# A fused four-layer graph network: the recurrence's 72 steps as one written-out list, and the convolution's first two tiles in another sequence

## What was changed

The loop and its register arithmetic go; all 72 steps stand in one list, in another order (the last ones in the same order), and the banks of a gate are waited for by the count of their last reader. In the convolution four instead of three weight blocks are transposed ahead of the first tile and the other three within its first two turns. All seven are copied before the first mix. The first tile's copy of mixed and its product come one turn earlier, ahead of the second tile's mix, and the second tile is split in two halves.

```diff
-            pOut, pPick, pTurn = BANK[0:2], BANK[2], BANK[3:8] + BANK[6:8]
-            AT_ONCE = 3
+            pOut, pPick, pTurn = BANK[0:2], BANK[2], BANK[3:8] + BANK[3:5]
+            AT_ONCE = 4
...
-                    if t < 3:
-                        for part in ((3,), (4, 5), (6,))[t]:
+                    if t < 2:
+                        for part in ((4,), (5, 6))[t]:
                             turn_weights(part)
...
                 def take_before(t, s, j, at):
                     if t == 0:
                         take(3)
+                        take(4)
                 def take_after(t, s, j, at):
                     if t == 0:
-                        take(4)
-                    if t == 1:
                         take(5)
                         take(6)
...
                 def low(t, s, j, at):
+                    if t == 1:
+                        for q, (ready, done) in enumerate(((first_hi, first_lo), (hi_done, lo_done))):
...
-                return [(2, apply0), (3, add_bias), (5, apply1), (2, low), (2, first_bias), (3, pick)]
+                return [(2, apply0), (3, add_bias), (5, apply1), (2, low), (2, first_bias), (1, pick)]
...
                 def first_mix(t, s, j, at):
                     if t == 0:
-                        pe.wait_ge(weights_sb, 3)
+                        pe.wait_ge(weights_sb, PARTS)
...
-                    if t:
+                    if t == 1:
+                        pe.wait_ge(first_lo, 2)
+                        mix_rows(t, s, range(2))
+                        pe.wait_ge(lo_done, 2)
+                        mix_rows(t, s, range(2, TB))
+                    elif t:
...
-                return [(4, product), (3, mix), (2, first_mix), (0, turn)]
+                return [(4, product), (3, first_product), (3, mix), (2, first_mix), (0, turn)]
...
-                return [(6, apply1), (0, norm_y), (5, root1), (3, copy_mixed), (2, high), (1, root0), (1, first_high)]
+                return [(6, apply1), (0, norm_y), (2, first_mixed), (5, root1), (3, copy_mixed), (2, high), (1, root0), (1, first_high)]
...
-            HEAD = [(0, k, 0, 0) for k in range(4)]
-            LOOP_TURNS = 3
-            LOOP = [(1, 0, 0, 2), (0, 4, 0, 4), (1, 1, 0, 2), (0, 5, 0, 4), (1, 0, 1, 2), (0, 6, 0, 4), (1, 1, 1, 2), (0, 7, 0, 4)]
-            REST = [(pi, k, step, 0) for pi, k, step in (
-                (1, 6, 0), (2, 0, 0), (1, 7, 0), (2, 1, 0), (1, 6, 1), (2, 0, 1), (2, 2, 0), (1, 7, 1),
...
+            ORDER = [
+                (0, 0, 0), (0, 1, 0), (0, 2, 0), (0, 3, 0), (0, 11, 0), (1, 0, 0), (0, 6, 0), (1, 1, 0),
+                (0, 10, 0), (0, 5, 0), (1, 0, 1), (0, 7, 0), (1, 5, 0), (0, 9, 0), (1, 1, 1), (0, 8, 0),
+                (1, 3, 0), (0, 4, 0), (1, 5, 1), (1, 4, 0), (2, 0, 0), (1, 3, 1), (1, 2, 0), (2, 1, 0),
+                (1, 4, 1), (0, 12, 0), (0, 15, 0), (2, 0, 1), (1, 2, 1), (0, 13, 0), (2, 4, 0), (2, 0, 2),
+                (2, 1, 1), (0, 14, 0), (2, 2, 0), (2, 4, 1), (2, 1, 2), (1, 6, 0), (2, 2, 1), (1, 7, 0),
...
-            def over(eng, visit, flush):
-                        if not last:
-                            flush(ts)
-                    if turns > 1:
-                        with eng.Fori(0, turns) as it:
-                            turn(it)
...
+            def over(visit):
+
+                for n in range(TAIL):
+                    visit(STEPS[n], STEPS[n - 1] if n else None)
+                return STEPS[TAIL - 1:]
...
-                            pe.wait_ge(gate_sb, ts.g - (len(prev.gates) if prev else 3) - (len(ts.gates) - 1 - j))
+                    for g in ts.gates:
+                        if BANK_READ[ts.n, g]:
+                            pe.wait_ge(gate_sb, BANK_READ[ts.n, g])
```

More of the change, by code:

```diff
@@ L746, in turn_weights @@
                     if part >= 5:
-                        pe.wait_ge(weights_sb, part - 1)
+                        pe.wait_ge(weights_sb, part - 4)
                     for g in range(4):
@@ L790, in on_act @@
                 act.copy(picked_rows[:, :, :], pPick[:, 0:EC * P].rearrange("p (c n) -> p c n", c=EC)).then_inc(picked_sb, 1)
-                for part in range(AT_ONCE - 1):
+                for part in range(2):
                     take(part)
@@ L794, in on_act @@
                 act.activation(aff2[:, 0:1], mv2[:, 1:2], ACT.Sqrt, bias=eps[:, 0:1]).then_inc(root_done, 1)
-                take(AT_ONCE - 1)
+                take(2)
                 def take_before(t, s, j, at):
@@ L872, in low @@
                         return
+                    if t == 1:
+                        for q, (ready, done) in enumerate(((first_hi, first_lo), (hi_done, lo_done))):
+                            half = slice(2 * q, 2 * q + 2)
+                            pool.wait_ge(ready, 2)
+                            pool.tensor_tensor(x1_lo[:, s, half, :], x1[:, s, half, :], x1_hi[:, s, half, :].bitcast(F32),
+                                               ALU.subtract).then_inc(done, 1)
+                        return
                     pool.wait_ge(hi_done, t + 1)
@@ L938, in mix_rows, with first_product, product_rows @@
                         pe.matmul(pMx[b][:, 0:3 * P], x1_lo[:, s, b, :], splitT_hi[:, :, :], start=False, stop=True).then_inc(mx_done, 1)
+                def first_product(t, s, j, at):
+                    if t == 0:
+                        pe.wait_ge(w_in, 16 * 5)
+                        product_rows(t, s)
                 def product(t, s, j, at):
+                    if t:
+                        product_rows(t, s)
+                def product_rows(t, s):
                     if late(t):
                         pe.wait_ge(z1_done, t - 1)
[L943 to L947, removed]
                     for b in range(TB):
@@ L973, in high @@
                         return
+                    if t == 1:
+                        act.wait_ge(x1_done, TB + 2)
+                        act.copy(x1_hi[:, s, 0:2, :], x1[:, s, 0:2, :]).then_inc(first_hi, 1)
+                        act.wait_ge(x1_done, TB + TB)
+                        act.copy(x1_hi[:, s, 2:TB, :], x1[:, s, 2:TB, :]).then_inc(hi_done, 1)
+                        return
                     act.wait_ge(x1_done, TB * t + TB)
@@ L980, in root0, with first_mixed, mixed_rows @@
                     n0.root(act, t, s)
+                def first_mixed(t, s, j, at):
+                    if t == 0:
+                        mixed_rows(t, s)
                 def copy_mixed(t, s, j, at):
+                    if t:
+                        mixed_rows(t, s)
+                def mixed_rows(t, s):
                     for b in range(TB):
@@ L1181, in recurrence @@
             TILES_G = [w // tw for w, tw in zip(WINDOWS, TILE_W)]
-            HEAD = [(0, k, 0, 0) for k in range(4)]
-            LOOP_TURNS = 3
-            LOOP = [(1, 0, 0, 2), (0, 4, 0, 4), (1, 1, 0, 2), (0, 5, 0, 4), (1, 0, 1, 2), (0, 6, 0, 4), (1, 1, 1, 2), (0, 7, 0, 4)]
-            REST = [(pi, k, step, 0) for pi, k, step in (
[6 rows of a table removed]
-            PLAN = [(1, HEAD), (LOOP_TURNS, LOOP), (1, REST)]
-            N_STEPS = len(HEAD) + LOOP_TURNS * len(LOOP) + len(REST)
+            ORDER = [
[9 rows of a table added]
+            N_STEPS = len(ORDER)
             TAIL = N_STEPS - LAST_STEPS
             ONE_SET = TAIL + 1
-            PLACE = {(pi, k): 2 * pi + k % 2 for part in (HEAD, LOOP) for pi, k, _, _ in part}
-            free = [4, 5, 0, 2, 1, 3]
-            for pi, k, step, _ in REST:
+            PLACE, free = {}, list(range(PLACES))
+            for pi, k, step in ORDER:
                 if step == 0:
@@ L1209, in recurrence @@
                     free.append(PLACE[pi, k])
-            ORDER = [(pi, k + more * it, step) for turns, part in PLAN for it in range(turns) for pi, k, step, more in part]
             def gates(step):
@@ L1230, in recurrence, with __init__ @@
             class TileStep:
[L1233 to L1240, removed]
+                def __init__(self, n, g, l):
+                    self.n, self.g, self.l = n, g, l
+                    self.pi, self.k, self.step = ORDER[n]
+                    self.group, self.part = divmod(self.k, TILES_G[self.pi])
+                    self.gates = gates(self.step)
+                    self.needs = behind(*ORDER[n])
+                    self.slot, self.place = n % 2, PLACE[self.pi, self.k]
+                    self.banks = pG[1] if n >= ONE_SET else pG[self.slot]
+                    self.fresh = n < 2
+                    self.ends = self.step == self.pi
                 def windows(self, H):
@@ new lines, in recurrence @@
+            STEPS, BANK_READ, reads = [], {}, {}
+            for n in range(N_STEPS):
+                ts = TileStep(n, STEPS[-1].g + len(STEPS[-1].gates) if n else 0, STEPS[-1].l + (STEPS[-1].step > 0) if n else 0)
+                STEPS.append(ts)
+                for q, g in enumerate(ts.gates):
+                    bank = ts.slot if n < ONE_SET else 1, g
```

(24 more changed lines are left out.)

## The computation

```python
x = _layernorm(x + _L0_gnn_ref(x, adj, ...))   # two products, batch norms
x = _layernorm(x + _L1_gnn_ref(x, W, adj, bias))   # convolution: 3 products with parts of adj
x = _layernorm(x + _L2_gnn_ref(x, adj, ...))   # two graph products, then the recurrence
x = _layernorm(x + _L3_gnn_ref(x, ...))        # attention over 256 edges
# in _L2_gnn_ref:
for p in range(1, MAX_SKIP + 1):
    nw = Tv // p
    wins = h[:, :nw * p, :].reshape(Bv * nw, p, Hd)
    last = _lstm_last(Wih[p - 1], Whh[p - 1], bih[p - 1], bhh[p - 1], wins)
    idx = jnp.arange(nw) * p + (p - 1)
    h = h.at[:, idx, :].set(last.reshape(Bv, nw, Hd))
# x is 64 x 128 x 128, float32
```

## Where the time went without the edit

| what | value |
|---|---|
| time, median of 3 runs | 648.96 us (648.95 to 652.49) |
| profiled execution, its own time | 647.98 us |
| its span | 646.2 us |
| busy: TensorE, VectorE, ScalarE, GpSimd | 604.8, 517.2, 475.0, 258.0 us |
| recurrence's matmuls (L1334) | 229.7 to 493.8 us, 1188 of them |
| gate activation of ScalarE (L1344), mean of 252 | 635 ns |
| matmuls in 280 to 290 us, TensorE busy 10.00 us, clock 1.00 | 45 |

### Its profile

The page is one execution under the profiler, slowest core; times in us unless marked ns, Lnnn a source line. Parts: engine busy times, 40 slices in busy tenths (PEclk is TensorE's granted clock), DMA queues, the critical chain, the costliest instruction groups (busy, mean ns, idle before and its releaser), DMA issues.

```text
span 646.2 us, 11623 instructions
## 1 busy us (share of the span) xinstructions
PE 604.8 (94%) x3806; PEld 521.7 (81%) x3806; DVE 517.2 (80%) x1371; ACT 475.0 (74%) x869; POOL 258.0 (40%) x330
## 2 busy tenths in 40 slices
PE   7999969999999989898989999999997899999994
PEld 6884469999989967676779999887776787778894
DVE  4997868888678857877878888877798997858995
ACT  3888768888764577778777786766578899756765
POOL 3225329989580014434442333333465675300000
PEclk9999989999999999989999999999998999999998
DMA  5443011210000000000000000000000000001222
GB/s 147 132 125 83 1 49 51 59 56 18 2 2 1 1 1 2 1 0 0 0 0 1 2 2 1 0 2 2 0 0 2 3 6 14 4 6 58 66 66 82
DMA packets 32782, 16.90 MB, mean 26 GB/s; under 512 B 1964, under 2 KB 32728, under 8 KB 32728
## 3 DMA queue, kind: packets, MB, share of 16 engines
q1 hardware_dynamic: 31672, 15.69, 8.3%
q10 hardware_dynamic: 1056, 0.52, 0.3%
HBM read 11.76 MB, written 4.46 MB: 25 GB/s over the span
## 4 chain that ended last, share of the span: by engine, by line
PE 73%; DVE 13%; ACT 6%; issue 4%; POOL 1%; SPq 1%; DMA 1%; DVEq 0%; ACTq 0%; POOLq 0%
PE banks L1334 27%; PE banks L951 7%; PE banks L741 4%; PE banks L1644 3%; DVE G L1383 3%; PE banks L608 3%; PE banks L1112 2%; PE banks L1657 2%; PE banks L1102 2%; PE banks L1515 2%; PE banks L1526 2%; DVE S_c L1405 2%; PE banks L1084 2%; PE banks L936 2%; PE banks L937 2%
## 5 line engine op out<-in xcount | busy, mean ns | idle before, releaser
L1344 ACT ACTIVATE G<-banks,lstm_b 128x512 f32<-128x512 f32 (+1 forms) x252 | 154.7, 635 | 56.2 <-PE banks L1334 46.3
L1334 PE MATMUL banks<-T_hi,WT_hi 128*128 128x512 f32 (+2 forms) x252 | 96.3, 382 | 12.4 <-POOL T_lo L1306 10.1
L1306 POOL TENSOR_TENSOR T_lo<-G,T_hi 128x512 f32 (+2 forms) x36 | 49.2, 1366 | 116.9 <-DVE T_hi L1386 116.9
L1334 PE MATMUL banks<-T_hi,WT_lo 128*128 128x512 f32 (+2 forms) x252 | 95.4, 379 | 0.0
L1334 PE MATMUL banks<-T_lo,WT_hi 128*128 128x512 f32 (+2 forms) x252 | 95.4, 378 | 0.0
L1309 POOL TENSOR_TENSOR S_lo<-G,S_hi 128x512 fp32r<-128x512 f32 (+1 forms) x36 | 45.5, 1264 | 75.2 <-DVE S_hi L1388 75.2
L1334 PEld LDWEIGHTS banks<-T_hi,WT_hi 128*128 128x128 f32 x252 | 48.2, 191 | 22.5 <-issue 9.0
L1383 DVE TENSOR_TENSOR G<-G 128x512 f32<-128x512 f32 (+1 forms) x72 | 47.2, 655 | 15.1 <-ACT G L1350 14.3
L120 DVE BATCH_NORM_STATS2 n_st<-z 128x6 f32<-128x128 f32 x256 | 55.9, 282 | 2.2
L1334 PEld LDWEIGHTS banks<-T_hi,WT_lo 128*128 128x128 f32 x252 | 48.4, 192 | 8.6
L1334 PEld LDWEIGHTS banks<-T_lo,WT_hi 128*128 128x128 f32 x252 | 48.3, 192 | 7.6
(11 more groups left out here) (245 smaller groups left out, 1592.8 us busy)
## 6 DMA issues: line engine op xcount, KB each, us to landing
xs_c<-in_x_dram SPq DMA_DIRECT2D x16, 256.0 KB, 2.7
out_dram<-os_ SPq DMA_DIRECT2D x16, 256.0 KB, 2.3
xs_a<-in_x_dram SPq DMA_DIRECT2D x14, 256.0 KB, 2.8
Wn<-in_L_gnn_Wih_dram SPq DMA_DIRECT2D x4, 256.0 KB, 3.6
score_rows<-sT SPq DMA_DIRECT2D x64, 4.0 KB
Wn<-in_L_gnn_Whh_dram SPq DMA_DIRECT2D x3, 256.0 KB, 5.0
xs_a<-in_x_dram ACTq DMA_DIRECT2D x2, 256.0 KB, 3.8
eT<-score_rows SPq DMA_DIRECT2D x2, 128.0 KB, 1.9
```

What stands on the lines that cost most here:

```text
L1306: pool.tensor_tensor(ts.windows(H_lo), h.rearrange("p (w b) -> p w b", b=GB), ts.windows(H_hi).bitcast(F32), ALU.subtract).then_inc(lo_don ...
L1334: ins = pe.matmul(cols(ts.banks[g], ts), w, h, start=(i == 0), stop=(i == len(parts) - 1))
L1344: act.activation(cols(G[:, ts.slot, g, :], ts), cols(ts.banks[g], ts), ACT.Tanh if g == G_ else ACT.Sigmoid, bias=lstm_b[:, 4 * ts.pi + g: ...
```

## On the chip

Faster: a run takes 1.2% less time than it did.

The changed kernel takes 641.27 us (median of 4; 641.07 to 643.25) against 648.96 us before; the ratio is 0.9878 with a 95% interval of 0.9845 to 0.9912, so it is 7.7 us faster. The profiled execution has a span of 639.5 us against 646.2 us, 6.7 us less. By stages that is: the start 0.84 us longer (the convolution's first yT_c begins at 83.25 instead of 82.41 us, in code that wasn't touched; in the seven further kernels with the new convolution it begins between 82.38 and 83.90 us, so this is spread from run to run), the convolution 1.5 us shorter, the recurrence 8.1 us shorter, and what stands behind it 1.9 us longer.

A forecast was written before the change was run, and what follows sets the result against it. TensorE should bound the recurrence but loses 14.5 of 86.7 us; 14.5 - 3 - 2 = 9.5 us off there, 1.5 us in the convolution: 649 - 9.5 - 1.5 = 638 us, 8 times in 10 between 630 and 644.

The forecast's parts named there:

- TensorE loses about 14.5 us in the looped part, and nothing is to be gained behind it: Recurrence, 241.3 to 328 us: 325 matmuls need 72 of 86.7 us, about 14.5 us lost; behind the loop TensorE is full.
- Branches and flushes are among the causes: Recurrence loop: 9.0 us of TensorE's instruction supply in four pieces fits the turns; each turn's flush empties ScalarE and VectorE.
- More steps between a result and its reader: Recurrence: four or more steps between result and reader, against 7.3 us of waits for T_lo made only just before.
- Heavy steps mixed among light ones: Recurrence: the new order mixes heavy steps (24 matmuls) with light ones (9); no size of its own.
- The new order begins with ten light steps, six more than before, which at 2.5 us each on ScalarE lose 3 us: Recurrence's start: a light step takes ScalarE 2.5 us against 2.0 us of matmuls; six more lose about 3 us.
- The 2 us left for later gaps: Recurrence after the first ten steps: VectorE, ScalarE and TensorE nearly level, so 2 us of the gain were left for gaps.
- The convolution gives 1.5 us: Convolution: the first product fills TensorE's wait at 91.74 to 93.1 us, weight transposes move into idle time; 1.5 us off.

## Afterwards

### Why the prediction was mostly right, and where it was wrong

The main cause of the 7.7 us is the new order of the steps, not the removal of the loop. With the former order written out in the same list, without loop and flush, the kernel took 0.9978 of the time before; with the new order 0.9878. The recurrence, from its first to its last matmul of T_hi with WT_hi, took 262.9 us before, 264.0 us in the former order as a list, and 254.8 us in the new one. Of these 8.1 us 6.5 us arise ahead of the last 21 steps, which stand alike in both lists; 1.5 us arise in the last two steps, where the clock was low before; no run ties those to the change. In the new order TensorE stands shorter at a step whose input isn't ready (T_lo: 7.3 us before, 1.9 us after, in 229.7 to 328 us), its granted clock stays full (mean 0.97 before and 1.00 after in 229 to 340 us), and less of the time it is starved by light steps (a tile's first, of 9 matmuls; a heavy step has 24).

Point by point:

- **TensorE loses about 14.5 us in the looped part, and nothing is to be gained behind it: right for the order.** The steps in another order gave 6.5 us and the convolution 1.5 us. Another 1.5 us came off in the recurrence's last two steps, which the forecast had put at nothing: before, the granted clock fell there (mean 0.90 in 477.4 to 493.9 us); now it stayed full until the recurrence had ended. With the new order and flushes, or with five readers brought nearer, the same steps took these 1.5 us again, so it doesn't belong to the order.
- **Branches and flushes are among the causes: wrong.** This is the step that failed. 9.0 us of "issue" in four pieces was read as the price of the loop's turns, beside 7.3 us of waiting for T_lo. In the trace of the kernel before these are the same four pauses, once in the row of the weight load and once in that of the matmul behind it. The longest (start, us, what; in brackets the idle time ahead of it):

```profile
241.26 0.19 PEld L1334 LDWEIGHTS banks<-T_hi,WT_hi 128*128 128x128 f32 x1 [3.37 <-issue]
241.27 0.66 PE L1334 MATMUL banks<-T_hi,WT_hi 128*128 x1 [2.94 <-POOL T_lo L1306]
```

  Nor do the four fit the turns, which began with the 5th, 13th and 21st step: counted by matmuls, they stand ahead of the 5th, 13th, 15th and 23rd step, and a fifth of 2.8 us, named T_lo in both rows, ahead of the 31st, behind the loop. All but the short one of the 13th (0.94 us at the matmul) stand ahead of steps that read a state made three steps before. In the former order as a list, without the loop, TensorE's matmuls waited 9.8 us for T_lo over the recurrence, against 10.1 us before, and the weight loads' 9.0 us of issue had become waits for T_lo. The data weren't there yet, loop or not. Flushing the last step at the four former places, without a loop, cost nothing: 0.9961 against 0.9978 in the former order, 0.9844 against 0.9878 in the new one.
- **More steps between a result and its reader: right in kind, too much was laid on it.** These are the pauses of the step above. Neighbours swapped in pairs, so that readers stand 4 steps back instead of 3, brought the former order from 0.9978 to 0.9938. Bringing readers in the new order back to 3 steps cost nothing measurable (0.9868), though waits of up to 2.7 us for T_lo came back. The early light steps are bound by ScalarE and VectorE anyway, and a wait of TensorE there is mostly hidden: ahead of the last 21 steps it took 157.2 us against 156.8 us.
- **Heavy steps mixed among light ones: right, and worth more than its place in the prediction.** With the former tiles, readers at least 4 steps back and every fourth step heavy the kernel took 0.9881 of the time before, as good as the new order within the intervals. The trace still has 2.4 us between the two recurrences (257.2 and 254.8 us), though that execution was 1.8 us slower than the median of its kernel: the new order also keeps four tiles of pi = 0 back for the later stretch, where TensorE is the bound. How the gain splits between spreading and keeping back stays open: with the new tiles two bunches of heavy steps cost nothing (0.9874).
- **The new order begins with ten light steps, six more than before, which at 2.5 us each on ScalarE lose 3 us: mis-sized.** The former order begins with eight light steps, so there are two more in a row, not six. And a light step takes 2.97 us, because ScalarE and VectorE wait for each other in turn. VectorE's product that makes the hidden state (start, us; its other operations between left out), changed kernel:

```profile
240.96 0.68 DVE L1381 TENSOR_TENSOR G<-G 128x512 f32<-128x512 f32 x1
...
243.94 0.68 DVE L1381 TENSOR_TENSOR G<-G 128x512 f32<-128x512 f32 x1
...
246.90 0.68 DVE L1381 TENSOR_TENSOR G<-G 128x512 f32<-128x512 f32 x1
...
249.88 0.68 DVE L1381 TENSOR_TENSOR G<-G 128x512 f32<-128x512 f32 x1
```

  and ScalarE in the same steps, which waits 0.46 us in each of them (in brackets):

```profile
238.70 1.27 ACT L1342 ACTIVATE G<-banks,lstm_b 128x512 f32<-128x512 f32 x2 [0.46 <-DVE G L1381]
239.85 0.63 ACT L1348 ACTIVATE G<-S_c 128x512 f32<-128x512 f32 x1
240.52 0.69 ACT L1342 ACTIVATE G<-banks,lstm_b 128x512 f32<-128x512 f32 x1
241.67 1.27 ACT L1342 ACTIVATE G<-banks,lstm_b 128x512 f32<-128x512 f32 x2 [0.46 <-DVE G L1381]
```

  TensorE reached the first S_hi matmul, in the eleventh step, at 254.7 us, 25.5 us after its first matmul (229.2 us) and behind 93 others; at 45 per 10 us these are 20.7 us. So the first ten steps lose 4.8 us. The kernel before shows the period too: the same product starts at 235.52 and at 238.52 us there. The 2 us left for later gaps were too few as well: in 260 to 280 us alone TensorE issued 77 matmuls where there is room for 90, which is 2.9 us. On the other side, the forecast left out 2.7 us that TensorE had lost ahead of the loop (40 matmuls in the 11.6 us from 229.7 to 241.3 us, where 8.9 us would do). These terms give 14.5 + 2.7 - 4.8 - 2.9 = 9.5 us again, where the steps in another order gave 6.5 us; the rest wasn't traced to a line.
- **The convolution gives 1.5 us: right in the trace** (from the first yT_c to the start of the last product 92.0 us before, 90.5 us after, 92.1 us with the former convolution put back, and 90.6 to 90.7 us in seven more kernels with the new one). The times don't resolve it: with the former convolution 0.9889 of the time before, with the new one 0.9878. The weight copies moved ahead hold the first mix up by 0.66 us; the earlier first product more than pays for that.
- **Not foreseen:** behind the recurrence 1.9 us are given back in the profile (646.2 - 492.6 = 153.6 us before, 639.5 - 484.0 = 155.5 us after). In one stretch of it the granted clock has a mean of 0.93, where the stretch that answers to it before had 1.00 (window: us, then busy time of TensorE, its weight loads, VectorE, ScalarE and GpSimd, clock, DMA share, GB/s; before, then after):

```profile
550.00:575.00 25.00, 24.36 (x233) 19.48 (x233) 18.21 (x48) 19.23 (x32) 5.21 (x12) 1.00 0.02 5
```

```profile
541.70:566.70 25.00, 24.27 (x224) 19.42 (x228) 17.79 (x47) 17.61 (x30) 5.25 (x12) 0.93 0.02 5
```

  That is (1 - 0.93) x 25 us, 1.75 us of full-rate time. It doesn't come from the new order: all nine kernels with the list, the former order and the former convolution among them, have 0.93 in the 25 us at this distance from the recurrence's end, and 155.2 to 157.1 us behind the recurrence. The only trace with the loop is the one before, and what the fall hangs on was not tried.

The forecast was 638 us, 11 us off, and the profile shows 6.7 us: 1.4 us are missing in the recurrence, 1.9 us were given back behind it, and the start took 0.84 us more. Without the 1.5 us of clock in the last two steps 3.0 us would be missing in the recurrence. By the medians 7.7 us came off. The order took away most of the waiting that the forecast had put down to the loop, though the loop was not its cause; that the time came out near the forecast owes something to this and to the clock.

### What to carry to other kernels

When engines hand steps of unlike weight to each other, try an order that gives the bounding engine a heavy step every few steps while the others work off light ones, and that keeps some light steps for the stretch where that engine is full; which of the two carries the gain stays open here. Count a light step by the period of its whole handshake in the trace (2.97 us), not by the sum of one engine's operations (2.5 us). One pause can stand in two rows of a profile under two names: compare the start times of a weight load and its matmul before adding their waits (here 3.37 us of issue and 2.94 us of T_lo at 241.3 us are one pause), and count which step it stands ahead of before putting it down to a loop's edge. Before unrolling a loop for speed, try the same order in a list: here that gave 0.2%, the convolution's part included.

### What the runs showed of the hardware

The granted clock of TensorE fell in four kernels in the recurrence's early steps, down to means of 0.83 in stretches of 10 us, so for a part of them to the lower of its two levels (1.2 GHz). These are the four whose longest wait of TensorE for T_lo or S_lo there was 2.7 or 2.9 us: the means of 229 to 340 us are 0.97 (before), 0.95 and 0.98 (former order in a list, without and with flushes) and 0.98 (new order with five readers 3 steps back). In the six others the longest such wait was 0.6 to 1.5 us, and the mean was 1.00. But a wait of that length did not always bring a fall: in the former order with flushes TensorE stood for 2.7 us until 240.7 us, and 240 to 250 us has a clock of 1.00; the one fall came in 320 to 330 us (0.83), behind a wait of 2.2 us. The former order in a list fell more often than the same order with flushes, and the two recurrences differ by about the time that this cost (264.0 and 260.3 us; 5.6 and 2.2 us of full-rate time lost).

That the recurrence's light steps are paced by two engines in turn (2.97 us, of which ScalarE waits 0.46 us), and that so much of TensorE's waiting among them is hidden, was not expected either: waits of up to 2.7 us and 2.2 us of lost clock in the new order with nearer readers made its recurrence only 2.0 us longer than the changed kernel's, and only 0.4 us of that lies ahead of the last 21 steps.
